# Adding two expert-weight tiles on GpSimd before TensorE transposes them, with four weight buffers and slots placed anew

## What was changed

In each half GpSimd adds the weights of the first two ungated heads into the second one's buffer, and TensorE transposes that sum once, in step 5 (first half) and step 11 (second half), in place of one transpose behind each of the two heads. ScalarE's weights go around four buffers in place of two, with the counts that free them written out in a table; weights 4 and 10 wait for the sum. The first sum stands ahead of GpSimd's second pair of products, the second one behind its copy of the next tile's input. The slots of the other TensorE work are moved.

```diff
-OUT_SLOTS = (5, 7, 8, 9)
-D_SLOTS = (0, 3, 5, 8)
-TURN_SLOTS = (4, 6)
-SCORE_SLOTS = (2, 3)
+OUT_SLOTS = (6, 7, 8, 9)
+SUM_SLOTS = (5, 11)
+D_SLOTS = (0, 2, 4, 8)
+TURN_SLOTS = (3, 7)
+SCORE_SLOTS = (1, 2)
...
+TURNS = 2 * NA - 2
+FREES = {0: -4, 1: -3, 2: -1, 3: 0, 5: 4, 6: 1, 7: 2, 8: 3, 9: 5, 11: 8}
...
-        mexp = [wk(HALF) for _ in range(2)]
+        mexp = [wk(HALF) for _ in range(4)]
...
+            def add_pair(t, hf):
+
+                pool.wait_ge(S["a_exp"], t * (2 * NA) + hf * NA + 2)
+                a, b = hf * NA % 4, (hf * NA + 1) % 4
+                g.tensor_tensor(mexp[b], mexp[a], mexp[b], ALU.add).then_inc(S["a_sum"], 1)
+
...
                 if comes(t + 1):
                     pool.wait_ge(S["cand_ok"], t + 2)
+                add_pair(t, 0)
                 products(t, 1)
                 add_heads(t, 0)
                 if comes(t + 2):
                     split_scores(t + 2, q)
                 if comes(t + AHEAD):
                     copy_xn(t + AHEAD, 1 - q)
+                add_pair(t, 1)
                 copy_x2(t, q)
...
             def a_turn(t, q, n):
                 hf = n // NA
-                if n % NA == 0:
+                if n % NA == 2:
                     need(pe, S["ct_used"], 2 * t + hf - 1)
                 pe.wait_ge(S["a_exp"], t * (2 * NA) + n + 1)
-                sum_up(mexp[n % 2], hf, n % NA == 0, False).then_inc(S["a_turned"], 1)
+                sum_up(mexp[n % 4], hf, n % NA == 2, False).then_inc(S["a_turned"], 1)
+
+            def pair_turn(t, hf):
+                pe.wait_ge(S["a_sum"], 2 * t + hf + 1)
+                sum_up(mexp[(hf * NA + 1) % 4], hf, False, False).then_inc(S["a_turned"], 1)
...
+                    if n in SUM_SLOTS:
+                        pair_turn(t, SUM_SLOTS.index(n))
...
-                    if n:
+                    if n and (n - 1) % NA > 1:
                         a_turn(t, q, n - 1)
-                    elif not first:
+                    elif not n and not first:
                         a_turn(t - 1, 1 - q, 2 * NA - 1)
...
-                need(act, S["a_turned"], t * (2 * NA) + n - 1)
-                f(mexp[n % 2], ps[:, n % RING, :], ACT.Exp, bias=nbias[q][:, h:h + 1]).then_inc(S["a_exp"], 1)
+                if n in (4, 10):
+                    act.wait_ge(S["a_sum"], 2 * t + n // NA + 1)
+                else:
+                    need(act, S["a_turned"], t * TURNS + FREES[n])
+                f(mexp[n % 4], ps[:, n % RING, :], ACT.Exp, bias=nbias[q][:, h:h + 1]).then_inc(S["a_exp"], 1)
```

More of the change, by code:

```diff
@@ L262, in program @@
             "dve_step", "dve_setup", "setup_pe", "setup_act", "act_vec", "phi0_ok", "x_turned", "xT_done", "fence",
-            "passed", "cand_ok",
+            "passed", "cand_ok", "a_sum",
             "y_full", "sq_done", "var_full", "var_ln", "rs_done", "norm_done", "vT_turned", "v_done",
```

## The program it belongs to

```python
q = xn @ wq.T                                    # 2 x 8 heads x 64
sim = einsum('pbnhd,hkpd->pbnhk', q, keys)       # 32 scores for each side and head
sx, ix = top_k(sim[0], 16); sy, iy = top_k(sim[1], 16)
all_scores = sx[..., :, None] + sy[..., None, :]
scores, pk = top_k(all_scores, 16)
indices = ix * 32 + iy                           # taken at pk
h = einsum('bnd,bnhkd->bnhk', xn, table_down[indices])
h = gelu(h) * softmax(scores)
out = einsum('bnhk,bnhkd->bnd', h, table_up[indices])
x = layernorm(x + out)
```

## Where the time went without the edit

| what | value |
| --- | --- |
| time, median of 3 runs | 869.22 us (866.52 to 873.17) |
| the profiled execution's own time | 871.65 us |
| its span | 869.9 us |
| TensorE matmuls busy | 804.9 us, 93% |
| VectorE busy | 640.1 us, 74% |
| ScalarE busy | 705.2 us, 81% |
| GpSimd busy | 386.3 us, 44% |
| chain that ended last | PE 79%, DVE 8%, ACT 7% |
| chain, costliest line | PE L514 (transposes) 25% of the span |

### Profiler output for the unedited kernel

The page is one execution under the profiler, slowest core; times in us unless marked ns, Lnnn a source line. Parts: engine busy times, 40 slices in busy tenths (PEclk is TensorE's granted clock), DMA queues, the critical chain, the costliest instruction groups (busy, mean ns, idle before and its releaser), DMA issues.

```text
span 869.9 us, 19155 instructions
## 1 busy us (share of the span) xinstructions
PE 804.9 (93%) x4531; PEld 614.1 (71%) x4531; DVE 640.1 (74%) x3425; ACT 705.2 (81%) x1239; POOL 386.3 (44%) x507
## 2 busy tenths in 40 slices
PE   5896899989867899999999999988999999999997
PEld 5332555756425678888888888866788888888886
DVE  3456566872057289999999999922999999999982
ACT  3786363455586899999999999868999999999996
POOL 1100005413121356656656557623566566565652
PEclk9998999999987999999999999999999999999999
DMA  8000000000000000000000000000000000000000
GB/s 216 1 0 0 0 1 0 0 1 0 0 0 1 1 1 5 5 6 3 3 6 3 3 6 5 5 7 0 2 5 8 3 3 6 3 3 6 3 4 10
DMA packets 13976, 7.23 MB, mean 8 GB/s; under 512 B 1372, under 2 KB 13808, under 8 KB 13936
## 3 DMA queue, kind: packets, MB, share of 16 engines
q1 hardware_dynamic: 13936, 6.78, 2.9%
HBM read 4.68 MB, written 2.10 MB: 8 GB/s over the span
## 4 chain that ended last, share of the span: by engine, by line
PE 79%; DVE 8%; ACT 7%; issue 3%; DMA 1%; SPq 1%; POOL 0%; DVEq 0%; ACTq 0%; POOLq 0%
PE ps L514 25%; PE ps L511 14%; PE ps L704 11%; PE ps L710 9%; PE ps L746 6%; PE ps L655 3%; PE ps L679 2%; PE ps L681 2%; PE ps L680 2%; ACT arena L864 1%; ACT arena L868 1%; DVE arena L1112 1%; PE ps L603 1%; DMA arena<-in_x 1%; PE ps L647 1%
## 5 line engine op out<-in xcount | busy, mean ns | idle before, releaser
L514 PE MATMUL ps<-ident,arena 128*128 128x128 f32 x1933 | 295.4, 275 | 9.2 <-DMA arena<-in_x 8.9
L514 PEld LDWEIGHTS ps<-ident,arena 128*128 128x128 f32 x1933 | 243.5, 142 | 51.4 <-issue 8.4
L979 ACT ACTIVATE arena<-ps,arena 128x512 f32<-128x512 f32 x384 | 276.8, 721 | 1.9 <-PE ps L710 1.6
L972 ACT ACTIVATE arena<-ps,arena 128x512 bf16<-128x512 f32 x384 | 274.3, 715 | 2.5 <-PE ps L704 1.8
L704 PE MATMUL ps<-sel,att_lo 128*128 128x512 f32 x384 | 192.5, 502 | 1.2 <-ACT arena L979 0.7
L439 POOL TENSOR_TENSOR arena<-arena 128x512 f32<-128x512 f32 x128 | 131.6, 1050 | 105.4 <-DVE arena L1266 100.2
L710 PE MATMUL ps<-arena,neg_ident 128*128 128x512 bf16 x384 | 146.9, 383 | 8.2 <-ACT arena L972 8.2
L1334 DVE SCALAR_TENSOR_TENSOR arena<-ps,arena 128x512 f32<-128x512 f32 x128 | 95.8, 749 | 48.8 <-PE ps L511 48.3
L448 POOL TENSOR_TENSOR arena<-arena 128x512 f32<-128x512 f32 x64 | 81.8, 1278 | 90.8 <-DVE arena L1334 90.8
L704 PEld LDWEIGHTS ps<-sel,att_lo 128*128 128x128 f32 x384 | 73.2, 191 | 18.7 <-ACT arena L979 13.0
L746 PEld LDWEIGHTS ps<-up,arena 128*128 128x128 f32 x512 | 76.1, 191 | 8.3 <-DVE arena L1341 2.0
(11 more groups left out here) (188 smaller groups left out, 1417.8 us busy)
## 6 DMA issues: line engine op xcount, KB each, us to landing
arena<-in_x SPq DMA_DIRECT2D x4, 512.0 KB, 6.2
out<-arena SPq DMA_DIRECT2D x32, 64.0 KB, 1.6
arena<-in_table_down SPq DMA_DIRECT2D x1, 512.0 KB
arena<-in_ffn_wq SPq DMA_DIRECT2D x1, 512.0 KB, 7.1
w<-in_W SPq DMA_DIRECT2D x2, 256.0 KB, 6.0
up<-in_table_up SPq DMA_DIRECT2D x1, 512.0 KB, 6.7
wsq<-in_squares SPq DMA_DIRECT2D x1, 320.0 KB
arena<-in_keys SPq DMA_DIRECT2D x2, 64.0 KB
```

The lines of the kernel that those rows point to most:

```text
L514: return mm(dst, src, idn, is_transpose=True, start=start, stop=stop, skip_group_check=True)
L972: f(pen[n % 2], ps[:, n % RING, :], ACT.Relu, bias=cutb[q][:, h:h + 1], scale=-BIG).then_inc(S["a_pen"], 1)
L979: f(mexp[n % 2], ps[:, n % RING, :], ACT.Exp, bias=nbias[q][:, h:h + 1]).then_inc(S["a_exp"], 1)
```

## On the chip

The kernel now needs 3.0% more time.

The changed kernel took 897.02 us (median of 4 runs, 893.86 to 900.16) against 870.55 us before (4 runs): a ratio of 1.0303, interval 1.026 to 1.0346. It is 3% slower.

What follows compares the result with a forecast made beforehand. TensorE was taken to set the pace, with a tile of 16.54 us. Removing 0.88 us of its work, 0.55 us kept, gives about 16.0 us; times 32 that saves 18 us, so 851 us, range 841 to 866 us.

Steps and rivals of the forecast that it cites:

- GpSimd's idle time takes the two adds: On GpSimd, each tile: two adds of 1.27 us, 2.5 us together, fit into its idle 6.2 us.
- Nothing is taken from ScalarE or VectorE: Per tile, their work stays: VectorE's 15.4 and ScalarE's 15.9 us busy; 15.66 us would put all three nearly at their limit.
- the sum of the first half comes late and ScalarE stalls, 882 us: Each tile: ScalarE stalls about 1.3 us, TensorE behind it, near 882 us; slower by over 1% had chance 0.08.
- A removed transpose gives 0.44 us, 0.88 us a tile, of which 0.55 us is kept: On TensorE: two transposes fewer a tile, 28 us over 32 tiles, of which 18 us is kept.
- The four buffers and the evener slots: ScalarE's weight buffers and TensorE's work order: they help ScalarE run ahead but add no gain of their own.

## Looking back

### Why the prediction was wrong

The forecast was 851 us, and the kernel took 897.02 us against 870.55 us before, 3% slower.

**The main cause.** VectorE's small instructions that take two tensors from SBUF wait until a GpSimd instruction that reads SBUF has ended. The change put GpSimd's work where VectorE makes the cuts (the score thresholds) of the next tile, a chain of small instructions. There an instruction on 8 elements a partition went from 172 to 1,058 ns, and one of two others from about 150 ns to over 1 us, in every tile. VectorE, 15.3 us busy in a tile of 16.42 us before, became 17.1 us busy in a tile of 17.45 us, and set the pace. When GpSimd was kept as long with memsets, which read nothing, in place of the sums, the time was 871.18 us, although one last link of the chain was still lengthened beside the memsets, from 153 to 700 ns. With memsets in place of the sums and also of GpSimd's subtraction for the split scores, which the first sum had pushed into the cuts, it was 864.58 us. So 897.02 - 864.58 = 32.4 us go with the reading instructions. GpSimd's being occupied costs about nothing: with sums of 8 columns the time was 863.58 us.

The Trainium skill, page "SBUF — State Buffer", section "Who interferes with whom", states the rule: "A DVE instruction with two SBUF inputs contends with a GpSimd instruction that reads SBUF, not with one that only writes it". The trace and the memset runs agree, with 1,058 ns beside a subtraction that reads and 172 ns beside a memset that only writes.

**The step that failed: that GpSimd's idle time takes the two adds, at no cost to another engine.** The 2.5 us of adds did fit into GpSimd's 6.2 idle us of a tile, and GpSimd stayed below its limit (146.99 of 200 us). What was not asked is when the idle time lay, and what ran on VectorE in it. GpSimd was idle from 510.88 to 513.58 us in a tile of the kernel before, and VectorE's chain of cuts began at 511.26: the idle time was the room in which those instructions ran at 150 to 170 ns. The trace before held a hint: one 8-element addition took 0.33 us and ended within 0.02 us of GpSimd's sum of the gated heads; in a kernel with the new slots and no sums, where nothing of GpSimd's lay beside it, it took 0.15 us.

**"Nothing is taken from ScalarE or VectorE", so they only cap the gain.** VectorE's instructions stayed the same and its busy time did not. Its 15.3 us of a 16.42 us tile left about 1.1 us, and the waits for GpSimd added 1.8 us.

**The rival that was named: the sum of the first half comes late and ScalarE stalls, 882 us.** The direction was right and the mechanism was not. In the changed kernel the first sum ends before ScalarE comes to the fifth weight, which waits for it:

```profile
509.17 1.28 POOL L452 TENSOR_TENSOR arena<-arena 128x512 f32<-128x512 f32 x1 [2.71 <-DVE arena L1286]
...
511.39 0.73 ACT L999 ACTIVATE arena<-ps,arena 128x512 f32<-128x512 f32 x1
```

The sum ends at 510.45, 0.94 us before the fifth weight starts at 511.39. With the second sum made still later, behind the cuts, the kernel became 6.5 us faster (890.57 us). With GpSimd occupied as long by memsets, behind the same waits, it took 871.18 us. ScalarE did wait, 1.23 us in the tile looked at, but for VectorE's reduction behind the delayed cuts.

**A removed transpose gives 0.44 us, 0.88 us a tile, of which 0.55 us is kept.** The size came out near the forecast: between the kernel with the new slots alone (a tile of 16.73 us) and the one whose sums have 8 columns (16.19 us) lie 0.54 us a tile, and 13.1 us between their medians, against a forecast of 18 us. Whether the rest is lost for the reason given, that VectorE and ScalarE come near their limits, was not tested. In the kernel with sums of 8 columns VectorE is busy 186.71 and ScalarE 192.22 of 200 us, and ScalarE waits 5.6 us in 12 tiles for TensorE's transposes.

**The four buffers and the evener slots, put at nothing.** They cost a little: alone they took 876.67 us, ratio 1.0074 (1.0043 to 1.0106). The trace suggests where: the scores now stand one step earlier, and TensorE waits about 0.3 us a tile ahead of them, just after ScalarE's normalising instruction has ended. That wait was not taken away in a run, so it is argued, not shown.

### What to carry to other kernels

Before work is given to an engine that "has room", look at what the other engines do in that room: here VectorE's instructions with two SBUF inputs waited for GpSimd's reading ones, and a 150 ns instruction in a dependent chain took 1 us. Where VectorE has as little to spare as here (1.1 us in a tile of 16.42 us), count each overlap of a GpSimd instruction that reads SBUF with a later two-input VectorE instruction as a wait up to GpSimd's end, and look for the same overlap again after a move: with the second sum put behind the cuts the wait went to the two small instructions that make ScalarE's biases (1.3 us), and the kernel stayed 2% slower than before.

### What the runs showed of the hardware

A held instruction, one of VectorE's that waits for GpSimd in this way, is shown as busy, not as waiting: the 128x8 instruction appears with a length of 1,058 ns and no idle time before it, so neither the list of waits nor the busy share names GpSimd. It is found by one line's duration before and after. The hold lasts to the end of the GpSimd instruction under way: with GpSimd's sums and subtraction in pieces of 128 columns two links of the cuts took 291 and 306 ns in place of about 1,050 to 1,230. The 128x512 instruction that cuts the gated heads, which reads PSUM and one SBUF buffer, isn't touched: it took 748 ns on average in the kernel before and 746 ns after the change, in which one ran from 650.46 to 651.20 beside a GpSimd sum from 650.11 to 651.39. That doesn't hold for every instruction with one SBUF input: a 128x8 product with a constant, all in SBUF, took 700 ns beside GpSimd's memsets and 297 ns beside the subtraction in pieces, where 153 ns was its time in the kernel before. The Trainium skill, page "SBUF — State Buffer", section "SBUF: two separate sides", calls the pair of SBUF ports that VectorE and GpSimd share "an exclusive lock, not a bandwidth split"; the matching ends (500.23 and 500.21 us, 515.66 and 515.63 us) agree with that.
